# Read-out input split in the perceiver, and one-copy sorted rows with six gather buffers in the expert stage

**Profiler page.** One profiled execution on the slowest core, in us unless ns is written; L12 is line 12 of the kernel. 1 busy time (PEld: TensorE's weight loads), 2 busy tenths in 40 slices (PEclk: granted clock), 3 DMA queues, 4 the chain that ended last, 5 costly groups with the idle time before them and its releaser, 6 DMA issues. The chain is left out here.

```text
span 3288.7 us, 43216 instructions
## 1 busy us (share of the span) xinstructions
PE 2769.2 (84%) x15650; PEld 2340.3 (71%) x15650; DVE 2119.2 (64%) x4240; ACT 1532.1 (47%) x3004; POOL 1470.3 (45%) x1086
## 2 busy tenths in 40 slices
PE   6889888978675899999999999999999877764546
PEld 5677777755433798989889898989989755553434
DVE  4766666642357677777777777777777675654223
ACT  2333333331024576767767676776767621121111
POOL 2444444330012455566656556565655534443223
PEclk9899999987775899999999999999999988887777
DMA  5111111114069434343333334343333154445442
GB/s 182 36 48 50 50 53 47 42 40 149 0 212 363 108 85 112 75 122 75 104 93 87 106 79 118 75 114 83 93 104 78 49 182 161 146 144 197 152 168 101
DMA packets 185803, 352.16 MB, mean 107 GB/s; under 512 B 51639, under 2 KB 57784, under 8 KB 178554
## 3 DMA queue, kind: packets, MB, share of 16 engines
q1 hardware_dynamic: 161309, 257.55, 27.7%
q0 software_dynamic: 13728, 61.83, 5.0%
q10 hardware_dynamic: 10560, 30.08, 2.3%
HBM read 163.24 MB, written 172.04 MB: 102 GB/s over the span
## 5 line engine op out<-in xcount | busy, mean ns | idle before, releaser
L1664 POOL TENSOR_SCALAR pa_Pr<-pa_Pr,pa_rs 128x590 f32<-128x590 f32 x512 | 904.6, 1771 | 647.6 <-DVE pa_rs L1886 647.4
L1890 DVE TENSOR_REDUCE pa_least<-pa_S 128x1 f32<-128x590 f32 x512 | 391.4, 765 | 189.4 <-PE pa_S L1728 187.3
L1841 DVE TENSOR_TENSOR pa_PTl<-pa_W,pa_PTh 128x512 fp32r<-128x512 f32 (+1 forms) x640 | 421.6, 684 | 26.0 <-ACT pa_PTh L1789 18.3
L1820 ACT ACTIVATE pa_Pr<-pa_S,pa_least 128x590 f32<-128x590 f32 x512 | 385.4, 753 | 102.9 <-DVE pa_least L1890 99.6
L1789 ACT ACTIVATE pa_PTh<-pa_W 128x512 fp32r<-128x512 f32 (+1 forms) x640 | 367.8, 596 | 114.3 <-PE pa_W L1739 98.1
L1739 PE MATMUL pa_W<-pa_ident,pa_Pr 128*128 128x128 f32 (+1 forms) x2560 | 365.4, 273 | 0.7 <-DVE pa_U L1841 0.6
L1739 PEld LDWEIGHTS pa_W<-pa_ident,pa_Pr 128*128 128x128 f32 (+1 forms) x2560 | 303.9, 142 | 23.3 <-DVE pa_U L1841 0.8
L1753 PE MATMUL pa_O<-pa_PTh,pa_V 128*128 128x512 f32 (+1 forms) x640 | 288.6, 451 | 12.4 <-DVE pa_PTl L1841 8.1
L1754 PE MATMUL pa_O<-pa_PTl,pa_V 128*128 128x512 f32 (+1 forms) x640 | 252.8, 395 | 0.0
L1726 PE MATMUL pa_S<-pa_U,pa_Qh 128*128 128x296 f32 (+1 forms) x1024 | 227.9, 304 | 5.4 <-DMA pa_Um<-pa_U 5.2
L1728 PE MATMUL pa_S<-pa_Um,pa_Ql 128*128 128x296 f32 (+1 forms) x1024 | 222.8, 299 | 0.0
(11 more groups left out here) (465 smaller groups left out, 7038.2 us busy)
## 6 DMA issues: line engine op xcount, KB each, us to landing
xs_s<-pa_Ql SPq DMA_DIRECT2D x60, 1088.0 KB
pa_Um<-pa_U SPq DMA_DIRECT2D x128, 147.5 KB
pa_Qh<-pa_Qh SPq DMA_DIRECT2D x128, 128.0 KB
o_s<-pa_O_pair SPq DMA_DIRECT2D x64, 256.0 KB, 2.6
ex_R<-o_s SPq DMA_DIRECT2D x8, 2048.0 KB, 10.8
z_s<-la_z_hi ACTq DMA_DIRECT2D x8, 1180.0 KB, 7.7
z_s<-la_z_lo ACTq DMA_DIRECT2D x8, 1180.0 KB, 9.7
pa_z_hi<-z_s SPq DMA_DIRECT2D x8, 1180.0 KB, 5.7
```

The costliest lines, as they stand in the source:

```text
L1664: pool.tensor_scalar(p, p, rs[:, g % 2, t:t + 1], None, ALU.mult).then_inc(*pool_s.mark("probs", n))
L1820: act.activation(Pr[g % 2][:, t, :], scored[n % 2], ACT.Exp, scale=-1.0, bias=least[:, g % 2, t:t + 1], accum_out=rs[:, g % 2, t:t + 1]).t ...
L1841: dve.tensor_tensor(out, src, f32(hi_ap), ALU.subtract).then_inc(*dve_s.mark(*name))
L1890: dve.tensor_reduce(least[:, g % 2, t:t + 1], scored[n % 2], AX, ALU.min).then_inc(*dve_s.mark("least", n))
```

**Timings so far.**

- median of three runs: 3293.01 us (3288.44 to 3294.64)
- the profiled execution's own time: 3290.5 us
- its span: 3288.7 us
- busy: PE, PE weight loads, DVE: 2769.2, 2340.3, 2119.2 us
- busy: ACT, POOL: 1532.1, 1470.3 us
- the chain that ended last, by engine: DMA 6%, PE 5%, DVE 4%, POOL 3%, issue 2%, ACT 1%
- its largest pieces of the expert stage: gathers of sorted rows 4%, loads of o_s 2%
- DMA: 352.16 MB, mean 107 GB/s

**Reference program.**

```python
# perceiver attention of layer 1: 8 batches, 16 heads of 64; queries are the 512 rows of x,
# keys are 77 context rows and the 512 rows themselves
sim = jnp.where(mask_full[:, None, None, :], jnp.einsum('bhid,bhjd->bhij', q * scale, k), max_neg)
attn = jax.nn.softmax(sim, axis=-1)
out = jnp.einsum('bhij,bhjd->bhid', attn, v).transpose(0, 2, 1, 3).reshape(b, m, 1024)
out = out @ Wout                                  # the read-out, 1024 -> 512
x = x + layernorm(out, ln_o_g, ln_o_b)

# experts of layer 1: E = 8, D = 512, H = 128
top1 = jnp.argmax(xt @ Wg.T, axis=-1)             # xt: 4096 tokens
xhat = (xt - mu) * jax.lax.rsqrt(var + 1e-5)
for e in range(8):
    h = gelu((xhat * ln_scale[e] + ln_bias[e]) @ W1[e] + b1[e])
    y = y + (top1 == e)[:, None] * (h @ W2[e] + b2[e])
x = x + y
```

**Modification.** The perceiver cuts each pair's output itself: ScalarE copies it to a high part, VectorE subtracts to get the low part, and both are stored, so that o_s becomes two tensors. The expert stage loads high and low directly into buffers of two batches each, and cut_o is gone. A sorted row holds the plain row and its two normalising numbers (516 words instead of 1028); after the gather ScalarE normalises the rows of a tile into two buffers XH of their own, from which TensorE transposes. Gathers go into six buffers in the space of the two-batch input buffers, each free for the next gather when VectorE has added the last quarter of its tile; the sums go to four result buffers, the former row buffers. The clearing of xs_s shrinks with it; the mask row of the perceiver passes through a small DRAM tensor. Two of the four weight buffers now lie in the space of Wout.

```diff
-        O = sb("O_pair", [P, T])
+        Os = pair("O", [P, T])
+        O = f32(Os[1][:, :])
...
             def store(p):
-                sp.wait_ge(*dve_s.after("O", 2 * p + 1))
-                sp.dma_start(o_s[p // BP, p % BP], O[:, :]).then_inc(o_out, 16)
+                sp.wait_ge(*dve_s.after("O lo", p))
+                for n in range(2):
+                    sp.dma_start(o_s[n][p // BP, p % BP], f32(Os[n][:, :])).then_inc(o_out, 16)
...
+                    if head(g - 2) and g % 2 == 1:
+                        p = (g - 2) // 2
+                        act.wait_ge(*dve_s.after("O", g - 2))
+                        act.activation(Os[0][:, :], O, ACT.Copy).then_inc(*act_s.mark("O hi", p))
...
+                    if head(g - 2) and g % 2 == 1:
+                        p = (g - 2) // 2
+                        dve.wait_ge(*act_s.after("O hi", p))
+                        lo(Os[1][:, :], O, Os[0][:, :], "O lo", p)
...
-    SLOTS = K + K // 2
+    SLOTS = 2 * K
...
-        o_raw = R[3][:, 0:K * T].rearrange("p (k t) -> p k t", t=T)
+        Y4 = [r[:, 0:NT * D].rearrange("p (t d) -> p t d", d=D) for r in R]
+        XH = [sb(f"XH{n}", [P, NT, D]) for n in range(2)]
...
-        NW = 4
-        o_flat = [z[:, :, :].rearrange("p k t -> p (k t)") for z in o]
-        Wt = [sb(f"Wt{n}", [P, WW], F32R)[:, :] for n in range(2)] + [z[:, 0:WW] for z in o_flat]
+        NW, NF = 4, 6
+        flat = lambda z: z[:, :, :].rearrange("p k t -> p (k t)")
+        Wt = [sb(f"Wt{n}", [P, WW], F32R)[:, :] for n in range(2)] + [flat(z)[:, 0:WW] for z in Wout]
+        F = [f32(flat(o[n // 3])[:, n % 3 * NT * RW:(n % 3 + 1) * NT * RW]) for n in range(NF)]
+        F4 = [r.rearrange("p (t w) -> p t w", w=RW) for r in F]
...
-            def load_o(b):
-                if b > 0:
-                    sp.wait_ge(*dve_s.after("olo", b - 1, K - 1))
-                sp.dma_start(o_raw, o_s[b:b + 1].rearrange("b k p t -> p (b k) t")).then_inc(o_in, 16)
+            def load_o(b, k0=0, k1=K):
+                if b >= 2:
+                    sp.wait_ge(*pe_s.after("wout", b - 2, NT - 1))
+                for n in range(2):
+                    sp.dma_start(f32(o[n][:, slot(b, k0):slot(b, k0) + k1 - k0, :]),
+                                 o_s[n][b:b + 1, k0:k1].rearrange("b k p t -> p (b k) t")).then_inc(o_in[b % 2] if k0 or b else o_first, 16)
 
             def load_x(b):
-                if b >= 3:
-                    sp.wait_ge(free[b % 3], 16 * NT * (b // 3))
-                elif b > 0:
-                    w_cut(sp, 2)
-                sp.dma_start(R4[b % 3][:, :, D:2 * D], x2_s[b:b + 1].rearrange("b (t p) d -> p (b t) d", p=P)).then_inc(x_in[b % 3], 16)
+                if b >= 4:
+                    sp.wait_ge(free[b % 4], 16 * NT * (b // 4))
+                sp.dma_start(R4[b % 4][:, :, 0:D], x2_s[b:b + 1].rearrange("b (t p) d -> p (b t) d", p=P)).then_inc(x_in[b % 4], 16)
...
             for b in range(B):
+                if batch(b + 1):
+                    load_o(b + 1)
+                    load_x(b + 1)
                 load_chunk(b)
-                if batch(b + 1):
-                    load_x(b + 1)
-                    load_o(b + 1)
                 store_chunk(b)
...
             def fetch_rows(i):
-                buffer_free(pool, i)
-                n = buf(i)
-                pool.indirect_dma_start(R[n][:, :], None, four_rows, bass.IndirectOffsetOnAxis(ap=src[:, i:i + 1], axis=0),
+                n = i % NF
...
+                if i >= NF:
+                    pool.wait_ge(*dve_s.after("free", "y", i - NF, NT - 1))
+                else:
+                    pool.wait_ge(*pe_s.after("wout", B - 1, NT - 1))
+                pool.indirect_dma_start(F[n], None, four_rows, bass.IndirectOffsetOnAxis(ap=src[:, i:i + 1], axis=0),
                                         bounds_check=HALF * REGION // NT - 1, oob_is_err=False).then_inc(rows_in[n], 16)
...
+            fetch_weights(0)
+            for n in range(4):
+                pool.wait_ge(free[n], sends(n))
+            pool.wait_ge(*dve_s.after("src"))
+            fetch_rows(0)
+            for i in range(1, NW):
+                fetch_rows(i)
                 fetch_weights(i)
-            for n in range(3):
-                pool.wait_ge(free[n], 16 * NT * rows_out[n])
-            pool.wait_ge(*dve_s.after("src"))
-            for i in range(3):
+            for i in range(NW, NF):
                 fetch_rows(i)
             for i in range(TILES):
                 pool.wait_ge(*dve_s.after("tok", i))
                 for j in range(NT):
                     pool.wait_ge(*dve_s.after("free", "y", i, j))
-                    pool.indirect_dma_start(out_rows, bass.IndirectOffsetOnAxis(ap=tok[:, i, j:j + 1], axis=0), R4[buf(i)][:, j, D:2 * D], None,
-                                            bounds_check=TOKENS - 1, oob_is_err=False).then_inc(free[buf(i)], 16)
-                if tile(i + 3):
-                    fetch_weights(i + 3)
-                    fetch_rows(i + 3)
+                    pool.indirect_dma_start(out_rows, bass.IndirectOffsetOnAxis(ap=tok[:, i, j:j + 1], axis=0), Y4[i % 4][:, j, :], None,
+                                            bounds_check=TOKENS - 1, oob_is_err=False).then_inc(free[i % 4], 16)
+                if tile(i + NW):
+                    fetch_weights(i + NW)
+                if tile(i + NF):
+                    fetch_rows(i + NF)
...
-                    pe.wait_ge(rows_in[buf(i)], 16 * (i // 4 + 1))
+                    pe.wait_ge(*act_s.after("xn", i, NT - 1))
                 for j in range(NT):
-                    m = pe.transpose(ps[:, j * P:(j + 1) * P], R4[buf(i)][:, j, c * P:(c + 1) * P], ident[:, :])
+                    m = pe.transpose(ps[:, j * P:(j + 1) * P], XH[i % 2][:, j, c * P:(c + 1) * P], ident[:, :])
...
-            def cut_o(b, k):
-                if batch(b):
-                    if k == 0:
-                        act.wait_ge(o_in, 16 * (b + 1))
-                    if b > 0 and k == K // 2:
-                        act.wait_ge(*pe_s.after("wout", b - 1, NT - 1))
-                    if b > 1 and k == 0:
-                        act.wait_ge(*pe_s.after("wout", b - 2, NT - 1))
-                    act.activation(o[0][:, slot(b, k), :], o_raw[:, k, :], ACT.Copy).then_inc(*act_s.mark("ohi", b, k))
...
+            def normalised(i, j):
+                n = i % NF
+                if j == 0:
+                    act.wait_ge(rows_in[n], 16 * (i // NF + 1))
+                    if i >= 2:
+                        act.wait_ge(*pe_s.after("rT", i - 2, C - 1))
+                act.activation(XH[i % 2][:, j, :], F4[n][:, j, 0:D], ACT.Identity, scale=F4[n][:, j, RSTD:RSTD + 1],
+                               bias=F4[n][:, j, SHIFT:SHIFT + 1]).then_inc(*act_s.mark("xn", i, j))
...
-                if tile(i + 1):
-                    for c in range(C):
+                for c in range(C):
+                    if tile(i + 1):
                         transposed_hi("rT", i + 1, c)
+                    if tile(i + 2):
+                        normalised(i + 2, c)
...
-            def cut_o(b, k):
-                if batch(b):
-                    dve.wait_ge(*act_s.after("ohi", b, k))
-                    dve.tensor_tensor(o[1][:, slot(b, k), :], o_raw[:, k, :], f32(o[0][:, slot(b, k), :]), ALU.subtract).then_inc(*dve_s.mark("olo", b, k))
...
+            def shift_of_x(b):
+                r = R4[b % 4]
+                dve.scalar_tensor_tensor(r[:, :, SHIFT], mv[1][:, :, 0], -1.0, r[:, :, RSTD], ALU.mult, ALU.mult)\
+                   .then_inc(*dve_s.mark("shift of x", b))
...
             def result(i, j):
+                n = i % NF
                 if j == 0:
-                    dve.wait_ge(rows_in[buf(i)], 16 * (i // 4 + 1))
-                    dve.tensor_scalar(tok[:, i, :], R4[buf(i)][:, :, 2 * D], valid[:, i:i + 1], FAR, ALU.mult, ALU.add)\
+                    dve.wait_ge(rows_in[n], 16 * (i // NF + 1))
+                    dve.tensor_scalar(tok[:, i, :], F4[n][:, :, TOKEN], valid[:, i:i + 1], FAR, ALU.mult, ALU.add)\
                        .then_inc(*dve_s.mark("tok", i))
-                x = R4[buf(i)][:, j, D:2 * D]
+                    dve.wait_ge(free[i % 4], sends(i % 4) + 16 * NT * (i // 4))
                 dve.wait_ge(*pe_s.after("y", i, j))
-                dve.tensor_tensor(x, bank_of["y", i, j][:, :], x, ALU.add).then_inc(*dve_s.mark("free", "y", i, j))
+                dve.tensor_tensor(Y4[i % 4][:, j, :], bank_of["y", i, j][:, :], F4[n][:, j, 0:D], ALU.add)\
+                   .then_inc(*dve_s.mark("free", "y", i, j))
...
-    o_s = scratch("o_s", B, INNER // P, P, T)
+    o_s = [scratch(f"o{n}_s", B, INNER // P, P, T) for n in range(2)]
...
-    xs_s = scratch("xs_s", E // 2 * (B * T + 32), 2 * D + 4)
+    xs_s = scratch("xs_s", E // 2 * (B * T + 32), D + 4)
```

(117 more changed lines are left out.)

43 lines of the change are left out of this document (19 added, 24 removed).

**Effect.** Faster: a run takes 5.4% less time than it did.

The changed kernel takes 3114.56 us (median of four runs, 3109.95 to 3116.59) against 3292.0 us for the kernel before in the same comparison; the ratio is 0.9461, interval [0.9446, 0.9476]. That is 177 us less. The forecast was 3112 us in a range of 3070 to 3165.

What follows compares the result with a forecast made beforehand. The prediction took token batches and expert tiles of the last stage to be bound by exposed loads, not an engine. 3293 - 100 (batches) - 98 (tiles) + 8 (perceiver) = 3103, with new waits 3112 us, range 3070 to 3165.

Steps and rivals of the forecast that it cites:

- a tile to about 14 us: Expert tiles: with gathers three tiles further ahead, a tile, before about 20.8 us apart, takes about 14 us.
- the last transposed part, DMA traffic: Expert tiles: waits expected to remain, with TensorE's 10.2 us leaving about 14 us a tile.
- the 10.2: Expert tiles: TensorE's time a tile, 10.2 us, counted within the about 14 us a tile.
- twelve full tiles: Expert tiles: twelve tiles gain 7 us each, besides 3 us for each of the three sparse last ones.
- 98 us for this stretch: Expert tiles: total gain of 98 us from twelve tiles, three sparse ones and 5 us at the first gather.
- 31 us for six batches and 100 us in all: Token batches: 31 us instead of 45; gain 14 us for six batches, 8 for the first two, 100 us.
- it has a batch to come in: Token batches: the heads' output grows to 4 MB instead of 2 MB, but has a batch's time to load.
- The miscounted term: Token batches: six batches at 45 us each were to gain 14 us each.
- 5 to 10 us for a copy and a subtraction a pair: Perceiver: copy and subtraction for each of 64 pairs, 1.3 us, charged as 5 to 10 us in all.
- The feared other side: Perceiver: TensorE waits for the added in-order work, 3.9 us a pair, 250 us, about 3353 us; slower 0.03.
- the 8 us in the sum: Perceiver: cost of the copy and subtraction as entered in the sum, 8 us, from a charge of 5 to 10.
- the 9 us held back for new waits: Whole kernel: some of each gain turns into new waits, so 3112 us instead of the summed 3103.

**Why the total was right and its parts were not.**

**Main cause.** The kernel became faster by 177 us because TensorE no longer stands still for loads in the expert stage, and therefore also keeps its full clock there. Among the tiles, where 129 us were gained, TensorE had waited for the gather of sorted rows in twelve of the 15 tiles, 10 to 11 us out of 20.8 us in most full ones. With six buffers and the gather issued as soon as a sum is made the wait is gone, and a tile takes 9.4 us at a clock of 0.96 instead of 0.76. With the gathers issued four tiles ahead instead of six (rows still narrow) a tile took 15.5 us at 0.83 and the kernel 3174.4 us: 60 us of the gain hang on these two tiles of lead. Among the token batches, where 64 us were gained, it is the input loaded a batch ahead. With that load issued at the end of the batch instead, everything else kept and the weights' load put first in the queue, the kernel took 3244.5 us instead of 3095.0.

**The tiles: right mechanism, mis-sized.** The forecast took a tile to about 14 us: TensorE's 10.2 us of busy time a tile, and 3.8 us of waits that would stay. It was 9.4 us, 8.7 us busy (130.6 us in 15 tiles) and 0.7 us of waits. The larger error is thus the waits, 3.1 us a tile: none of those named (the last transposed part, DMA traffic) was there to a sizeable amount. The smaller one, 1.5 us, is the 10.2: it was read at a granted clock of 0.76, which was itself a result of the stop. In the token batches before, TensorE paused from 2874.0 to 2884.9 us; the clock fell to 0.50 in the pause, stayed at 0.50 for five microseconds of work behind it and came back to 1.00. Among the tiles it was the same: 0.50 from 3104 to 3112 us, the first half of it a pause, then 0.97. The Trainium skill, "TensorE: Matmul & The Clock Gate", section "Part 1: The HAM clock gate", states that there are two levels, 1.2 and 2.4 GHz, that the lower one is the default and that activity releases it; this case's windows agree, with 0.50 behind the pause and 1.00 in full stretches. The same split shows in the sums of the stretch: TensorE's waits fell from 138.5 to 27.5 us and its busy time from 153.2 to 131.7 us. The forecast also let twelve full tiles gain, but only nine of them had waited behind the first gather. It was 98 us for this stretch and 129 us were gained.

**What the rows' width brought.** Lead and width act together, and only a part of this is separated. With a lead of four the narrow gather landed in 8.0 to 8.4 us and not 10.2 to 10.7, and a tile took 15.5 us and not 20.7. With the lead of the change, gathering the narrow rows twice in tiles 6 to 14 brought the kernel from 3114.6 to 3133.2 us, 15 us of it among the tiles. So the bytes, or the extra issue and the one tile less of lead that came with them in that run, still cost 1.7 us a tile. How much of the remaining gain at the lead of four (5 us a tile) is the shorter landing (2 us), how much the new buffer between gather and transposes, which lets transposes go on while the next rows land, and how much the earlier release of the buffers, was not separated.

**The token batches: one step missed, one miscounted.** The forecast said 31 us for six batches and 100 us in all; 64 us were gained. Where nothing else stood in the way a batch took 27.5 us, with TensorE busy for nearly all of it. The pieces of the stretch, cut where the gate's logits of a batch are turned back by TensorE (us; the column before the last is the changed kernel with only the weights' load put in front again):

| piece | before | changed | weights' load first | forecast gain |
|---|---|---|---|---|
| last score to the second batch's mark | 142.5 | 147.5 | 127.0 | 16 |
| four steps, to the sixth batch's mark | 179.9 | 121.3 | 115.8 | 56 |
| to the first gather | 67.1 | 57.1 | 57.1 | 28 |

The step that was missed: the forecast took the larger load of the heads' output to be harmless because it has a batch to come in, and overlooked what stands behind it in SyncE's queue. The change moved the loads of 4 MB and of x ahead of the 0.5 MB piece of expert weights, on which TensorE works four times early in the stage. In the case looked at it was used 15 us after its issue; TensorE waited for it 19.7 us in four times, and the first two batches lost 5 us instead of gaining 16. With the weights' load in front again and nothing else changed the kernel took 3095.0 us; 26 of the 36 us missing here came back. The miscounted term is the end: the forecast took 45 us as the old time of six batches, but only five had the stop of 10 to 12 us. Once the last input was loaded, the old kernel needed 33.3 us for a batch and not 45, so the last piece gained 10 us where 28 were charged. The steps between gained 16 us each with the weights in front, 2 us more than forecast.

**The price of the doubled bytes was not separated.** With the heads' output loaded at the end of a batch the token batches took 448.6 us, 59 us more than in the kernel before the change, although the cutting was gone from ScalarE and VectorE (they are busy 3.6 and 21 us a batch against 7.8 and 27). So less work on these two engines does not by itself make the batches faster. But in the batches looked at this run also issued its load about 6 us later than the kernel before did (4.7 us behind TensorE's stop, and not 1.5 us ahead of it), and the second of its two loads landed after 15.8 us where the single one took 10.6. How long the batches would take with the doubled bytes and the old time of issue is open, and so is whether an input cut in the expert stage could have been loaded a batch ahead as well.

**The perceiver: the sign right, the size too small.** The forecast charged 5 to 10 us for a copy and a subtraction a pair, because ScalarE and VectorE have room. It was 21.6 us, 0.34 us a pair. Without the two instructions, with both stores kept, the perceiver took 1517.4 us against 1533.6 with them and 1512.0 before. An engine with spare time still runs in order: the waits of TensorE for the low parts of the probabilities and of V between 1300 and 2500 us rose from 6.6 to 19.8 us, and were 6.5 us with the two instructions left out. The feared other side, 3.9 us a pair on the path, 250 us, did not occur; less than a tenth of it did.

**The sum.** 31 us more among the tiles, 36 us less among the batches, 14 us more cost in the perceiver than the 8 us in the sum, 3 us less ahead of the perceiver, and the 9 us held back for new waits: the errors cancelled. That 3114.6 us came out beside 3112 is luck: the three stretches were missed by 31, 36 and 14 us.

**What to carry to other kernels.**

Where TensorE stops for a load in every round, the busy time read from that trace is at a mixed clock and is too high as the floor of the new round: here 10.2 us a tile before and 8.7 us after. Count in how many rounds the stop really stands before multiplying; here it was five batches and not six, and nine full tiles and not twelve. When a load grows or moves ahead in an in-order DMA queue, list what stands behind it and when that is needed; here 0.5 MB behind 5 MB cost 20 us, and the old order took nothing else away worth as much. Work moved to an engine with spare time is paid for in delay of what stands behind it in that engine's order, here 0.25 us a pair for 1.3 us of work.

**What the runs showed of the hardware.**

The issue of a DMA by SyncE is not always short. The load of x took 0.37 us to issue before the change; behind a store of 1 MB and loads of 4 MB just put in the queue it took 5.07 us, with the next issue waiting for it. A 0.5 MB load landed in a median of 5.4 us before, and 5.9 us with the load in front again.

DMA rates while those loads run, in a window of the changed kernel:

```profile
2785.00:2793.00 8.00, 8.00 (x47) 6.81 (x46) 7.15 (x17) 2.07 (x4) 3.53 (x6) 1.00 1.05 389
```

All 16 engines are busy and move 389 GB/s. The Trainium skill, "DMA: Bandwidth & Descriptors", section "Specifications", states an HBM limit of about 358 GB/s for a core, which is half of what it gives for the memory that two cores share, and a ceiling of 435 GB/s at the SBUF ports; the measurement lies above the first and below the second, and it decides here, on a chip where one core runs.
